# Loading expert numbers into TensorE registers: one per tile in every step, in place of four in every fourth

**Profiler page.** How to read it: one execution, slowest core, us unless ns; L and a number is a source line. 1 busy time by engine, 2 the same in 40 slices (tenths; PEclk the granted TensorE clock), 3 DMA queues, 4 the chain that set the end, 5 groups by cost and what they waited for, 6 DMA issues and landing times.

```text
span 371.9 us, 6346 instructions
## 1 busy us (share of the span) xinstructions
PE 301.0 (81%) x1953; PEld 250.2 (67%) x1953; DVE 248.7 (67%) x656; ACT 204.2 (55%) x435; POOL 156.0 (42%) x120
## 2 busy tenths in 40 slices
PE   0879999898968999898989993099899989999600
PEld 0368665455448898796768883088888989989500
DVE  2288678889375476724998999276767667676415
ACT  1476777697375345236557674146656656656400
POOL 7600014145300152000157888506667767667720
PEclk9989989999999999999999999569999999999955
DMA  5398997001289100400125376216768777787497
GB/s 152 95 345 273 323 327 243 2 0 49 65 248 392 40 3 0 86 0 2 28 78 163 139 224 248 84 59 120 125 121 127 129 128 121 132 131 123 58 227 258
DMA packets 47131, 50.83 MB, mean 137 GB/s; under 512 B 5036, under 2 KB 45420, under 8 KB 47100
## 3 DMA queue, kind: packets, MB, share of 16 engines
q1 hardware_dynamic: 38540, 39.42, 34.0%
q0 software_dynamic: 8560, 11.02, 18.1%
HBM read 28.02 MB, written 22.40 MB: 136 GB/s over the span
## 4 chain that ended last, share of the span: by engine, by line
PE 45%; DMA 13%; DVE 12%; issue 11%; POOL 11%; ACT 6%; POOLq 0%; SPq 0%; DVEq 0%; ACTq 0%
PE bank L1301 35%; POOL slots_d L568 9%; DMA sum_d<-y,dest 5%; DMA slot_rows<-slots_d 3%; PE bank L1595 2%; DMA sums_in<-sum_d 2%; DVE g_sb L1057 2%; PE bank L1619 1%; POOL wgath L510 1%; PE bank L1404 1%; ACT exd L662 1%; PE bank L1629 1%; PE bank L1630 1%; DVE kx L964 1%; PE bank L1620 1%
## 5 line engine op out<-in xcount | busy, mean ns | idle before, releaser
L578 POOL DMA_INDIRECT sum_d<-y,dest x47 | 73.0, 1554 | 44.3 <-ACT y L848 22.9
L568 POOL DMA_INDIRECT slots_d<-rows,slot x32 | 40.0, 1250 | 12.8 <-issue 9.4
L1301 PE MATMUL bank<-e_gu_h,e_in_h 128*128 x94 | 35.1, 374 | 0.4 <-DVE e_in_l L1218 0.4
L1595 PE MATMUL bank<-consts,slot_rows 128*128 128x128 f32 x94 | 19.3, 287 | 17.3 <-DMA slot_rows<-slots_d 17.3
L519 POOL TENSOR_TENSOR ex<-ex,rtotal 128x512 f32<-128x512 f32 x8 | 8.4, 1049 | 57.4 <-DVE rtotal L985 57.4
L1301 PE MATMUL bank<-e_gu_l,e_in_h 128*128 x94 | 31.0, 330 | 0.0
L1301 PE MATMUL bank<-e_gu_h,e_in_l 128*128 x94 | 31.0, 330 | 0.0
L840 ACT ACTIVATE sil<-bank 128x176 f32<-128x176 f32 x47 | 14.9, 317 | 26.6 <-PE bank L1301 26.6
L848 ACT ACTIVATE y<-bank,wd 128x256 f32<-128x256 f32 x47 | 22.3, 475 | 9.7 <-PE bank L1630 9.7
L1218 DVE TENSOR_TENSOR e_in_l<-bank,e_in_h 128x256 fp32r<-128x256 f32 x47 | 19.6, 417 | 9.1 <-ACT e_in_h L836 8.9
L1595 PEld LDWEIGHTS bank<-consts,slot_rows 128*128 128x128 f32 x94 | 11.8, 146 | 19.0 <-DMA slot_rows<-slots_d 18.7
(11 more groups left out here) (273 smaller groups left out, 1039.2 us busy)
## 6 DMA issues: line engine op xcount, KB each, us to landing
slot_rows<-slots_d SPq DMA_DIRECT2D x47, 144.0 KB, 2.5
slots_d<-fill SPq DMA_DIRECT2D x5, 1152.0 KB, 12.5
e_gu<-in_e_gu SPq DMA_DIRECT2D x8, 704.0 KB, 10.2
sum_d<-fill SPq DMA_DIRECT2D x3, 1152.0 KB, 12.9
dnA<-in_e_dn SPq DMA_DIRECT2D x2, 1024.0 KB, 7.7
sums_in<-sum_d SPq DMA_DIRECT2D x2, 1024.0 KB, 7.4
sgu<-in_s_gu SPq DMA_DIRECT2D x10, 128.0 KB, 2.3
res<-in_x SPq DMA_DIRECT2D x2, 512.0 KB, 4.5
```

What stands on the lines that cost most here:

```text
L568: pool.indirect_dma_start(slots_d, bass.IndirectOffsetOnAxis(slot[:, i * TOPK + k:i * TOPK + k + 1], 0), rows[:, i, :], None, bounds_check ...
L578: pool.indirect_dma_start(sum_d[s % SUMS], bass.IndirectOffsetOnAxis(dest[:, s % RING:s % RING + 1], 0), y[:, s % RING, :], None, bounds_c ...
L1301: ins = MM(out, a_, b_, start=start and j == 0, stop=stop and j == len(parts) - 1, **kw)
L1595: ins = TR(bank[2 + s % 2][:, P * k:P * k + P], slot_rows[:, s % RING, P * k:P * k + P], I)
```

**Starting point.**

- median of 3 runs: 376.13 us (376.0 to 379.05)
- profiled execution: its own time: 373.75 us
- profiled execution: span: 371.9 us
- granted TensorE clock, mean of the span: 0.944
- TensorE matmuls busy: 301.0 us (81%)
- TensorE weight loads busy: 250.2 us (67%)
- VectorE busy: 248.7 us (67%)
- ScalarE busy: 204.2 us (55%)
- GpSimd busy: 156.0 us (42%)

**Task.**

```python
logits = h @ router_w.T
probs = softmax(logits, axis=-1)
top_vals, top_idx = jax.lax.top_k(probs, 4)
...
g = jnp.einsum('nh,ehi->eni', h, w_gate)      # E = 16, H = 256, I = 176
u = jnp.einsum('nh,ehi->eni', h, w_up)
y = jnp.einsum('eni,eih->enh', silu(g) * u, w_down)
routed = jnp.einsum('enh,ne->nh', y, comb)
return (routed + sigmoid(h @ sh_gate_w) * shared).reshape(orig)
```

**Patch.** Ahead of the loop TensorE loads the expert numbers of the first 3 tiles (6 before). In the loop, step s loads one number, that of tile s+3, for as long as there is such a tile; before, steps 3, 7, 11 and so on each loaded the numbers of the next four tiles (the last of them, in step 43, that of the one tile left).

```diff
--- before.py
+++ after.py
@@ -1631,7 +1631,7 @@
 
             pe.wait_ge(who_ready, 1)
             pe.wait_ge(shared_added, 4)
-            experts = list(experts_of(0, PIPE0 + RING))
+            experts = list(experts_of(0, 3))
             turn_in(0)
             turn_in(1)
             pe.wait_ge(egu_lo, EXP)
@@ -1640,8 +1640,8 @@
                     turn_in(s + 1)
                 if s < SLOT_TILES:
                     gate_up(s)
-                if s % RING == PIPE0 + 1 and s + RING - 1 < SLOT_TILES:
-                    experts.extend(experts_of(s + RING - 1, min(RING, SLOT_TILES - s - RING + 1)))
+                if s + 3 < SLOT_TILES:
+                    experts.extend(experts_of(s + 3, 1))
                 if 1 <= s <= SLOT_TILES:
                     if s == 1:
                         pe.wait_ge(shared_added, 8)
```

**After the run.** The kernel now needs 0.86% less time.

With one number loaded in every step the kernel takes 374.38 us (median of 20 runs) against 377.11 us before (20 runs beside them): ratio 0.9914, 95% interval 0.9891 to 0.9936, so 3.2 us less of 376.13 us. The profiled executions of both kernels were faster than their medians (373.75 us before; 370.66 us after, the fastest of the 20), so the time saved is taken from the ratio, and the traces are used for where time goes inside the loop.

The account below looks back on a forecast made before the run. TensorE was taken to bound the loop over the 47 slot tiles. 7.7 - 1.5 - 1.5 = 4.7 us less, so 376.1 - 4.7 gives 371.4 us, range 368.0 to 375.5.

Parts of the forecast that it names:

- The pauses, 7.7 us: In the slot-tile loop, TensorE's pauses of 0.77 us for each of ten loads of four go: about 7.7 us less.
- Single loads, 1.5 us: In the loop, 44 one-number loads on TensorE cost 0 to 0.08 us each; 1.5 us taken in all.
- the slow side: In the loop, each of 44 single loads shows its whole 0.30 us: 5.5 us more, 381.6 us; slower by over 1% 0.08.
- Waits for rows, 1.5 us: In a loop without pauses, TensorE waits more for slot_rows, whose DMA earlier tiles' sums release: 1.5 us more.

**Why the prediction was right, and where its sum was off.**

The prediction was that pauses of 0.77 us for each of ten loads of four would go (7.7 us), that single loads would cost 1.5 us, that later waits for rows would take back another 1.5 us, and that 4.7 us would be left. Measured were 3.2 us, inside the range and on the forecast side. The likeliest outcome by the prediction, faster by over 1% (0.64), did not come about: 0.9% lies within 1% (0.28). And the sum came near by two errors of opposite sign: it took off at least 1.0 us too much for single loads and 3.2 us too little for waits. With the loads sized right and the waits as forecast it would have said about 6 us.

**Main cause of the measured outcome.** The change removed the pauses of TensorE's sequencer, and 4.7 of the 7.8 us came back at once, nearly all of it as waits for rows that the loop fetches through a ring of its own. Over 42 steps of the loop the excess over 2.00 us a step went from 9.7 us (7.8 of pauses, 1.9 of late rows) to 6.6 us (late rows but for 0.25). The ring, from a tile's output through its sum in memory, the pick of weights four tiles later and the load of rows four tiles after that, came round in 10.44 us for five steps in the trace after, 2.09 us a step, where TensorE needs 2.00. Before, the pauses made a step 2.23 us on average, 11.2 us for five, so they hid most of it. That the ring and its late rows were what held the changed kernel is shown by taking them out: with eight buffers for the rows and eight places for a tile's weights and destinations, four of each before, its 42 steps took 84.5 us in place of 90.6, and no wait for rows was left.

**The pauses, 7.7 us: right in size and sign.** The trace after has no idle time of the transposes of act put down to issue in the loop, and steps with a load each come every 1.99 to 2.01 us where no data is late.

**Single loads, 1.5 us: too high.** With ring and waits out of the way (eight row buffers and eight places for weights and destinations) the changed kernel's 42 steps took 84.5 us, 2.01 us each, with a load of 0.30 us in every one. That leaves at most 0.5 us for all of them. The prediction took its upper bound, 0.08 us a load, from one step whose piece between the transposes of the rows and the first transpose of act took 1.35 us with a load, beside 1.27 us without; in the changed kernel the same piece took 1.27 us with a load in it (274.08 to 275.35 us). One result speaks the other way: leaving the loads out of the loop altogether gave medians 2 to 3 us lower, but with overlapping intervals, without the address instructions too, and with a longer loop in one trace and one 0.6 us shorter in the other; where those medians come from was not settled. The bigger cost forecast for the slow side, 0.30 us shown in every step, did not come about.

**Waits for rows, 1.5 us: the term that was mis-sized.** They rose by 4.7 us (0.25 us of it VectorE's). The two waits in the rows before (0.46 and 0.20 us) were read as what the ring costs without pauses too, but each came within five steps after a pause of 0.8 us or so, which had given the ring time. The length of the ring should have been added up and divided by its steps: 2.09 us against 2.00 over 42 steps is 3.8 of the 6.6 us. The rest is put down to row loads that take up to 3.9 us to land where the median is 2.5; that share is argued, not measured by itself.

**What the prediction did not see: the pause and the ring are not two costs.** With the eight row buffers and the eight places on the kernel before, which keeps its loads of four, the time fell from 379.2 to 365.9 us (ratio 0.9661), and the load of four, still 1.00 us long, cost little: a load and the step behind it took 0.19 us more than two plain steps, where they had taken 0.78, and the 42 steps took 86.1 us, only 1.6 us more than with single loads. A load of four costs what of it sticks out behind the 1.04 us of gate and up products queued ahead. Where rows are early it starts about 0.5 us after VectorE has finished the low part of the tile's input, and VectorE did that work behind its wait for the sums; late rows hold the sequencer in the same way. So the ring made the sequencer late: the load started 0.41 us (median) after the gate products' start, and 0.13 us before it with both edits. The 0.5 us are four address instructions of TensorE's sequencer, the first of which starts 0.04 us after that low part is done. So most of the 7.8 us of pauses were the ring's work too: the two edits alone took 5.9 us of them away. On a kernel without the ring the change of this study shortened the loop by 1.6 us in the traces in place of 3.15; by the times it is worth 0.3 to 0.6% there in place of 0.9%, a difference within the intervals.

With one of the two edits alone the change kept its worth: 0.8% with the eight places, 1.2% with the eight row buffers. The first left rows landing late, the second left VectorE waiting (19.3 us in 32 waits from 252 to 338 us in the changed kernel), and either one was enough to hold up TensorE. The differences between those worths are no larger than the intervals of the ratios.

**What to carry to other kernels.**

A pause on the busiest engine may be covering a ring of buffers that runs nearly as slow: before counting its removal as a gain, add up the latencies once round the ring (10.4 us here), divide by the steps it spans (5), and take that as the floor of a step. The price of a long instruction in an engine's sequence is its end against the end of the work queued ahead, so look at what lets it start, and do not look at the matmuls alone: a wait can stand on an address instruction of the sequencer. Here, freeing that start and the rows together was worth more (3.4%) than splitting the load (0.9%). It took eight places in place of four for two small buffers (128 x 2 and 128 x 1 numbers a tile), together with eight row buffers.

**What the runs showed of the hardware.**

A register load from SBUF on TensorE took 302 ns (median) for one number, with single ones up to 672 ns, and 1.00 to 1.29 us for four, so 0.25 to 0.32 us a number. What stands behind it in the program waits for it: in eight traces with 212 loads in the loop, the next matmul of the program, the first transpose of act, never started less than 0.16 us after the load's end. The Trainium skill's page "Runtime: NRT & Kernel Launch", section "Instruction fetch mechanics", gives about 200 ns a register for the runtime's own such loads from HBM, even in bulk; the runs agree that several numbers in one load save little, at 250 to 320 ns each from SBUF.

TensorE's sequence does not run far past work that is not ready. The Trainium skill's page "Perfetto Trace Analysis", section "Tensor Engine Instruction (MATMUL, LD_WEIGHTS)", has a matmul pushed into a wait queue first and its semaphores met there. By that rule the sequencer would go on past transposes whose rows have not landed; in the kernel before, it went on only 0.04 us after they had landed, in nine of the ten steps with a load of four, and there the measurement decides. For the gate products the rule is not put to the test: the wait for their operands stood on an address instruction of the sequencer, and the register load started 0.5 us after the last operand was done, never before it.

Loads of 144 KB of rows landed after 2.1 to 3.9 us in one and the same loop, beside sums that took 3.5 to 4.4 us; what makes single ones slow was not tried.
